# A node stage between attention layers as a pipeline over groups of seven blocks, and another order on ScalarE in the gated collects

## What was changed

Three things. The node stage becomes one pipeline: PE, ACT and DVE each walk turns t, and in a turn handle group t of the update ("n": product, leaky step, norm) and an earlier group of the queries and keys ("q"), while ScalarE takes the squares and two of the casts of the table. Its loop now holds layers 0 to 2, layer 3 is written out. The source table is split after the spread instead of before it, under a second `table_ready`. `project`, also used in five other places, has two buffers. In `gated`, ScalarE's two steps change places.

```diff
-                walk(nc, act, NS, [(0, raised), (1, mj)])
+                walk(nc, act, NS, [(1, mj), (0, raised)])
...
+        PROJ, NORM = (("q", 2), ("n", 0)), (("n", 1), ("q", 3))
+        PART, REST = (("z1", 2), ("k1", 4), ("z0", 1), ("k0", 3)), (("z", 2), ("k", 4))
...
             def project(src, k, w, n):
                 hold(pe, "pe", (x_ready, At.x + 1))
+                turned_rows(src, 0, 0, W96)
                 for j in range(NB7):
+                    r = j % 2
+                    if j + 1 < NB7:
+                        turned_rows(src, 1 - r, j + 1, W96)
+                    hold(pe, "pe", (proj_evac, At.proj + j + 1))
+                    if j > 1:
+                        hold(pe, "pe", (proj_out, At.proj + j - 1))
+                    product(r, k, w, n, (4 + 2 * r) * 512, P)
...
+            def nodes(i, update=True, queries=True):                      # TensorE
...
+                for t in range(NB7 + 3):
+                    for kind, g in n.pieces(t, *n.proj):
+                        if kind == "q":
+                            hold(pe, "pe", (normed, n.b_norm + nth(n.norm, "n", g)))
+                        turned_rows(z, 0 if kind == "n" else 1, g, W96 if kind == "n" else H)
+                    for kind, g in n.pieces(t, *n.proj):
+                        hold(pe, "pe", (proj_evac, n.b_proj + nth(n.proj, kind, g)))
...
+                            product(0, W96, ww_c[:, :], H, (4 + g % 2) * 512, H)
...
+                            product(1, H, wqk_c[:, :], W96, 6 * 512, P)
...
+            def nodes(i, gain, shift, update=True, queries=True):         # VectorE
...
+                for t in range(NB7 + 6):
+                    for kind, g in n.pieces(t, *n.norm):
...
+                        if kind == "n":
...
+                                do(dve.tensor_scalar(u, ps_n, 0.01, None, ALU.mult))
+                                do(dve.tensor_tensor(u, u, ps_n, ALU.max))
+                                dve.sem_inc(proj_out, 1)
+                                do(dve.tensor_tensor(u, u, group(z3, g, H), ALU.add))
...
+                            do(dve.tensor_reduce(nn_a[:, blk], u, AX.X, ALU.add))
+                            do(dve.scalar_tensor_tensor(u, bc7(nn_a[:, blk]), -1.0 / H, u, ALU.mult, ALU.add))
+                        else:
+                            dve.wait_ge(proj_mm, n.b_proj + nth(n.proj, kind, g))
+                            do(dve.tensor_reduce(ln_a[:, two].rearrange("p (b k) -> p b k", k=2), ps_q, AX.X, ALU.add))
+                            do(dve.scalar_tensor_tensor(yq4[:, blk], bc14(ln_a[:, two]), -1.0 / H, ps_q, ALU.mult, ALU.add))
+                            dve.sem_inc(proj_out, 1)
+                        dve.sem_inc(centred, 1)
...
+                    for kind, g in n.pieces(t, *n.norm):                  # reduce the squares that ScalarE made
...
+                    for kind, g in n.pieces(t, *n.norm):                  # root is there: scale, gain, shift
...
             def layer(l):
+                spread(l + 2, l * 3 + 2)
+                split(yq3[:, :, 0:H], tsk[:, :, :, 0:H], H, x_ring)
                 ones_col(tsk[:, :, :, H])
                 do(dve.memset(nmax[:, :], -BIG))
-                begin(map_a)
-                spread(l + 2, l * 3 + 2)
+                dve.sem_inc(table_ready, 1)
                 scores(l)
...
+            with dve.Fori(0, L - 1) as l:
...
+                layer(l)
+                query_weights(l + 1)
                 dve.sem_inc(x_ready, 1)
+                nodes(l + 1, lnew[:, 0:H], lnew[:, H:2 * H])
+                table_ends()
+                dve.sem_inc(table_ready, 1)
+                begin(map_a)
...
+            layer(L - 1)
+            dve.sem_inc(x_ready, 1)
+            nodes(L, lnew[:, 0:H], lnew[:, H:2 * H], queries=False)
```

More of the change, by code:

```diff
@@ L54 @@
 BT = P * C8
-LAYER_CHAIN = 51
+LAYER_CHAIN = 170
 PARAMS = 7 + 6 + 2 + 3 + 2 * 9 + 1
-LAST_X = 1 + 2 * L + 1 + 1 + 1 + 1 + 1
-LAYER_PROJ, LAYER_LN, LAYER_X = 2, 2, 2
+LAST_X = 1 + L + 5
 KPIECE = 10
@@ L128, in walk, with nth @@
         turn(n + u, n % W + u)
+def nth(order, kind, g):
+    at = [k for k, _ in order].index(kind)
+    turn = g + order[at][1]
+    return sum(min(max(turn - lag + (i <= at), 0), NB7) for i, (_, lag) in enumerate(order))
 def build(nc, a, out):
@@ L194, in build @@
         scratch = arena[:, scratch_at:scratch_at + NB * 2 * WK]
-        xt_sb = hot_t.bitcast(F32)[:, 0:NB7 * P]
+        xt = [hot_t.bitcast(F32)[:, r * NB7 * P:(r + 1) * NB7 * P] for r in range(2)]
         assert scratch_at + NB * 2 * WK <= main.at and 4 * 2 * ROW <= 4 * ROWG + 2 * ROW
@@ L204, in build @@
         ln_a, ln_b, ln_c, ln_d = (sb(f"ln_{c}", [P, 2 * NB]) for c in "abcd")
+        nn_a, nn_b, nn_c, nn_d = (sb(f"nn_{c}", [P, NB]) for c in "abcd")
         map_a = sb("map_a", [P, NS + 2 * U], I32)
@@ L231, in build @@
         vec = {n: sb("v_" + n, [P, H]) for n in ("gn", "bn", "gamma", "beta", "b1", "b2", "b3")}
-        lpar = sb("layer_vec", [P, L * 6 * H])
-        lcur = sb("layer_cur", [P, 6 * H])
+        lqk_all = sb("layer_vec_qk", [P, L * 4 * H])
+        lnew_all = sb("layer_vec_new", [P, L * 2 * H])
+        lnew = sb("layer_new", [P, 2 * H])
+        lqk = sb("layer_qk", [P, 4 * H])
         wqk = sb("wqk", [H, L * W96])
@@ L359, in build @@
         q = {n: sem("rank_" + n) for n in (
-            "sd", "t", "te", "mcp", "mx1", "mx2", "row", "look", "upd", "prod", "base", "eq", "rank", "slot",
-            "ea1", "ea2", "eat", "eate", "hid", "act", "g", "kept", "filled")}
+            "sd", "t", "te", "mcp", "mx", "row", "look", "upd", "prod", "base", "eq", "rank", "slot",
+            "ea", "eat", "eate", "hid", "act", "g", "kept", "filled")}
         ea_staged = [sem(f"ea_staged{u}") for u in range(U)]
@@ L395, in build, with group, node_piece, __init__ @@
         out_stored = sem("out_stored")
+        PROJ, NORM = (("q", 2), ("n", 0)), (("n", 1), ("q", 3))
+        PART, REST = (("z1", 2), ("k1", 4), ("z0", 1), ("k0", 3)), (("z", 2), ("k", 4))
+        GC = NB7 * H
+        def group(t, g, w):
+            return t[:, g * NB7:(g + 1) * NB7, 0:w]
+        def node_piece(o, w=H):
+            v = scratch[:, o * GC:o * GC + NB7 * w]
+            return v.rearrange("p (b k c) -> p b k c", k=2, c=H) if w == W96 else v.rearrange("p (b c) -> p b c", c=H)
+        u_n = [node_piece(r) for r in range(2)]
+        rest_z = [node_piece(2 + r) for r in range(2)]
+        rest_k = [node_piece(4 + r) for r in range(2)]
+        sq_n, sq_q = node_piece(6), node_piece(7, W96)
+        yq4 = yq[:, :].rearrange("p (b k c) -> p b k c", k=2, c=H)
+        class Node:
+            def __init__(self, i, update=True, queries=True):
+                self.update, self.queries = update, queries
+                first = isinstance(i, int) and i == 0
+                self.norm = tuple(o for o in NORM if o[0] == "n" or queries)
+                self.proj = tuple(o for o in PROJ if (o[0] == "n" and update) or (o[0] == "q" and queries))
+                self.out = tuple(o for o in NORM if (o[0] == "n" and update) or (o[0] == "q" and queries))
+                self.b_proj = NB7 if first else i * (2 * NB7)
+                self.b_norm, self.b_rest, self.b_part = i * (2 * NB7), i * (2 * NB7), i * (4 * NB7)
+                self.b_ln = i * (2 * NB7) + 1
+            def pieces(self, t, *kinds):
+                for kind, lag in kinds:
+                    if 0 <= t - lag < NB7:
+                        yield kind, t - lag
         def hold(eng, name, *waits):
@@ L448, in _ @@
                 par(vec[n][:, :], a[k].partition_broadcast(P))
-            lp = lpar[:, :].rearrange("p (l k c) -> p l k c", l=L, c=H)
-            for j, k in enumerate(("gq", "gk", "bq", "bk", "go", "bo")):
-                par(lp[:, :, j, :], a["L0_gnn_" + k].partition_broadcast(P))
+            for every, names in ((lqk_all, ("gq", "gk", "bq", "bk")), (lnew_all, ("go", "bo"))):
+                lp = every[:, :].rearrange("p (l k c) -> p l k c", l=L, c=H)
+                for j, k in enumerate(names):
+                    par(lp[:, :, j, :], a["L0_gnn_" + k].partition_broadcast(P))
             wq3 = wqk[:, :].rearrange("p (l c) -> p l c", l=L)
@@ L568, in _, with layer @@
                 sp.wait_ge(ht_stored[s], NS // 4 * 16)
-            with sp.Fori(0, L) as l:
+            def layer(l):
                 spread(l + 2, row_b)
@@ L573, in _ @@
                 walk(nc, sp, NS, [(0, load_node_hots(l * 3 + 4)), (2, load_edge_hots(hot_ea, l + 1))])
+            with sp.Fori(0, L - 1) as l:
+                layer(l)
+            layer(L - 1)
             walk(nc, sp, NS, [(0, load_rows(HM_C1, row_a, True)), (3, store_edge_hots(hot_eb, 1))])
@@ L656, in _, with layer @@
             gather(ed_g, ROWG, 0, 0, gt["mj"], 0)
-            with pool.Fori(0, L) as l:
+            def layer(l):
                 gather(ed_k, ROW, l * 2 + 1, l + 1, at["prod"], l * NS, l)
```

(158 more changed lines are left out.)

115 lines of the change are left out of this document (79 added, 36 removed).

## The program it belongs to

```python
gate = silu(edge_attr @ F1W + F1b) @ F2W + F2b + (ei * (ej @ adapt)).sum(-1)
msg  = gate * h[dst] * (cw * mj)[:, None]
h    = _ln(h + segment_sum(msg, src) / tot[:, None], gn, bn)
for i in range(4):
    Q = _ln(h @ Wq[i], gq[i], bq[i]);  K = _ln(h @ Wk[i], gk[i], bk[i])
    ...                                   # scores, softmax and sums over the edges of each node
    z = jnp.concatenate([h, aggi], axis=-1) @ Wu[i]
    z = jnp.where(z > 0, z, 0.01 * z)
    h = _ln(h + z, go[i], bo[i])
```

## Baseline

| | us |
|---|---|
| median of 2 runs | 18509.69 (18508.0 to 18511.39) |
| the profiled execution's own time | 18492.02 |
| its span | 18490.0 |
| mean granted TensorE clock | 0.682 |

### Profiler output for the unedited kernel

One profiled execution on the slowest core, in us unless ns is written; L12 is line 12 of the kernel. 1 busy time (PEld: TensorE's weight loads), 2 busy tenths in 40 slices (PEclk: granted clock), 3 DMA queues, 4 the chain that ended last, 5 costly groups with the idle time before them and its releaser, 6 DMA issues.

```text
span 18490.0 us, 657594 instructions
## 1 busy us (share of the span) xinstructions
PE 12946.3 (70%) x194380; PEld 10860.5 (59%) x194381; DVE 13367.0 (72%) x32592; ACT 7378.8 (40%) x22431; POOL 5793.5 (31%) x5353
## 2 busy tenths in 40 slices
PE   2999999154334887678876887588767576477675
PEld 1777778144334776566665766577656465466564
DVE  4777776656666797579866896679769565478864
ACT  0333332133333556445563556355653020056410
POOL 0777774611220133203330234113320413303113
PEclk9999999996556855595557655585555555595555
DMA  8222226336664788569883888478867534369744
GB/s 333 54 56 57 57 56 38 79 130 184 167 167 130 242 220 232 158 226 221 221 246 138 234 214 246 133 246 220 230 186 249 144 118 144 83 233 307 209 142 123
DMA packets 3886537, 3176.77 MB, mean 172 GB/s; under 512 B 2472820, under 2 KB 3258774, under 8 KB 3886350
## 3 DMA queue, kind: packets, MB, share of 16 engines
q1 hardware_dynamic: 2883486, 1490.02, 30.7%
q0 software_dynamic: 364096, 862.51, 17.0%
q10 hardware_dynamic: 638768, 821.84, 12.3%
HBM read 2026.60 MB, written 1144.88 MB: 172 GB/s over the span
## 4 chain that ended last, share of the span: by engine, by line
PE 27%; issue 8%; DVE 8%; another core or an unknown queue 2%; DMA 2%; DVEq 2%; ACT 2%; ACTq 0%; POOLq 0%; SPq 0%; POOL 0%
PE ps L1052 9%; PE ps L1088 7%; PE ps L1073 4%; PE ps L1129 3%; PE ps L1112 3%; DVE arena L1521 2%; DMA arena<-chunk_gated,idx_stage 2%; ACT arena L802 1%; PE ps L1036 1%; DVE arena L1537 1%; DVE arena L1411 1%; DVE arena L1507 1%; DVEq L106 1%; PE ps L1032 1%
## 5 line engine op out<-in xcount | busy, mean ns | idle before, releaser
L652 POOL DMA_INDIRECT arena<-chunk_keys,idx_stage x1820 | 1741.3, 957 | 6989.3 <-issue 2693.4
L1088 PE MATMUL ps<-arena 128*128 128x49 bf16 x56160 | 2776.5, 216 | 1597.1 <-DVE arena L1537 1218.6
L1052 PE MATMUL ps<-arena 128*128 x56160 | 3118.8, 208 | 1075.4 <-DVE arena L1507 646.0
L1052 PEld LDWEIGHTS ps<-arena 128*128 128x128 bf16 x56160 | 2666.8, 103 | 1527.8 <-issue 1377.0
L1088 PEld LDWEIGHTS ps<-arena 128*128 128x128 fp8e4 x56160 | 2469.8, 118 | 1811.4 <-issue 1751.8
L1073 PE MATMUL ps<-arena 128*128 x37440 | 1932.6, 209 | 1313.3 <-DVE arena L1507 735.8
L1073 PEld LDWEIGHTS ps<-arena 128*128 128x128 bf16 x37440 | 1670.7, 113 | 1626.8 <-issue 1542.7
L1507 DVE TENSOR_SCALAR arena<-arena,iota_row 128x1024 bf16<-128x1024 uint8 x2600 | 1988.5, 765 | 868.9 <-PE ps L1052 849.4
L780 ACT ACTIVATE arena<-ps 128x392 f32<-128x392 f32 (+1 forms) x3900 | 1712.3, 481 | 2021.5 <-PE ps L1052 2010.5
L1521 DVE TENSOR_TENSOR arena<-arena 128x392 f32<-128x392 f32 x2340 | 1324.5, 566 | 1240.3 <-PE ps L1088 489.2
L625 POOL DMA_INDIRECT edge_records<-arena x1600 | 2005.2, 1253 | 571.4 <-issue 442.9
(11 more groups left out here) (283 smaller groups left out, 18815.0 us busy)
## 6 DMA issues: line engine op xcount, KB each, us to landing
arena<-node_hot_a SPq DMA_DIRECT2D x2340, 256.0 KB
chunk_keys<-arena ACTq DMA_DIRECT2D x1820, 196.0 KB, 1.9
chunk_rows<-arena ACTq DMA_DIRECT2D x1040, 196.0 KB, 2.1
arena<-edge_hot_a SPq DMA_DIRECT2D x1560, 128.0 KB
chunk_gated<-arena ACTq DMA_DIRECT2D x520, 324.0 KB, 2.2
arena<-edge_records SPq DMA_DIRECT2D x1040, 160.0 KB
arena<-edge_records SPq DMA_DIRECT2D x520, 196.0 KB
arena<-edge_hot_b SPq DMA_DIRECT2D x780, 128.0 KB
```

Of the source, the lines that this page charges most:

```text
L652: pool.indirect_dma_start(out=arena[:, scratch_at + o * w:scratch_at + (o + 1) * w], out_offset=None, in_=tab, in_offset=bass.IndirectOffs ...
L1052: last = pe.matmul(psv[:, 2 * r + j // tpb, (j % tpb) * w:(j % tpb + 1) * w], ht4[:, s, j * P:(j + 1) * P], tab_d[:, bass.ds(b * (3 * 2 * ...
L1088: last = pe.matmul(psv[:, bank + r, 0:WK], he4j[:, s % 4, j, :], low_part(i, s, j), start=j == 0 and i == 0, stop=j == C8 - 1 and i == 2)
```

## Timing with the edit

Change in run time: -3.8%.

The changed kernel takes 17806.46 us (median of 2 runs, 17792.0 to 17820.92) against 18509.69 before: ratio 0.962, 95% interval 0.9579 to 0.9661. The profiled execution's span is 17790.3 us, mean granted TensorE clock 0.692.

The account below looks back on a forecast made before the run. The prediction saw time lost to VectorE idling for the weights' column in the first collect and to engines taking turns in the node stage; 340 us plus 360 us made 700 saved, so 17,810 us, range 17,670 to 18,040.

Parts of the forecast that it names:

- First collect: First gated collect: copying the weights' column first removes 1.3 us of VectorE idling in 260 chunks, about 340 us.
- The step of the argument that mattered: First gated collect: with the column copied first, the sums end near 4904.8 and VectorE asks for them at about 4906.
- Second collect: Second gated collect, 3.05 us a chunk: kept by VectorE, busy 89% of it, so nothing gained.
- Node stages between layers: Between a layer's sums and the next table: pipelining cuts about 186 us to about 103, three times, 250 us saved.
- The turn of the pipeline over groups of seven blocks: Pipelined node stage: 12.5 us a group with both parts, from VectorE passes of about 0.51 and 0.86 us.
- VectorE bounds the stage: Pipelined node stage: VectorE sets the pace at 12.5 us a group, TensorE needing some 10 us.
- First and last node stage: Node stages at both ends: the first should give 40 us, the last 20.
- The five other projections: Projections outside the node stages, now double-buffered: 10 us saved in each.
- The split of the source table: In the layers: the split moves behind the spread and stays about as exposed.
- Reload of ScalarE's function table between squares and roots: Node stages: 1.28 us a load, which with exposed handoffs of about 4 us a step leaves nothing saved.
- the slower alternative: Whole kernel: node stages save nothing, collect chunks gain nothing and cost 0.4 us: 18,600 us; slower given chance 0.01.

## Afterwards

### Why the prediction was right, and which of its steps missed

The prediction was 17,810 us in a range of 17,670 to 18,040; the measured time is 17,806. The main cause of the outcome is what it named first: in the gated collects ScalarE copied the weights' column only behind the next step's eight sums, and VectorE stood still for it. With nothing but that order changed, the kernel before took 347 us less (ratio 0.9812, interval 0.9796 to 0.9829). With nothing but that order put back, the changed kernel was 364 us faster than the kernel before, instead of 703. So the order is half of the gain. The other half is the node stage as a pipeline, 271 us over five stages by the traces, and smaller changes that partly cancel.

That the sum was met to 4 us is luck. The collect, the node stages and the ranking walk came out some 150 us worse than forecast, and the layers' edge loops, the second collect and the other projections some 150 us better.

- **First collect, 340 us forecast, 324 measured.** VectorE's wait for the copied column went from 1.62 us to 0.36 us in the steps looked at, and the mean step from 5.56 to 4.32 us. The step of the argument that mattered held: the sums now start later, yet VectorE needs them 1.6 us after their end, so the delay of the one cost nothing to the other.
- **Second collect, 0 forecast, 27 us measured with the order alone.** VectorE was busy for 89% of 300 us in its middle, and the prediction took that for the bound and expected nothing. VectorE's work stayed the same (694 and 692 us busy) and the collect still got shorter, so VectorE alone did not set its pace. The share of the DMA engines was 1.05 before (299 GB/s) and 1.08 after (309 GB/s). That the copied column, which also releases the gather's buffer, let the transfers start sooner fits these numbers and was not tested.
- **Node stages between layers, 250 us forecast, 212 measured.** The turn of the pipeline over groups of seven blocks was mis-sized, 14.48 us against 12.5. The durations of the single operations were right, 12.2 us together; the time between them, 2.3 us a turn, was left out. That VectorE bounds the stage was right: with two of its operations on the queries and keys left out, the turn fell by exactly their time, 1.78 us. The Trainium skill, in "VectorE: DVE Perf Modes", section "The TRN2 errata — SBUF-src ops pay a fixed extra latency per instruction", says that an operation from SBUF pays a fixed cost, put at about 150 cycles of 0.96 GHz. The rows agree: 2.61 us for 2352 elements and 0.51 for 336 give 1.04 ns an element and 0.16 us besides. By these rows cutting a pass in seven costs six times 0.16 us, and still VectorE's busy time in a stage stayed at 90 us (93 before), since ScalarE took the squares and two casts.
- **First and last node stage, 40 and 20 us forecast, 37 and 22 measured.** Right, though given without a working.
- **The five other projections, now with two buffers, 50 us forecast, 78 by the traces.** The first gave 12 us, the four behind the layers 66 together (with the second collect's 27 us taken off). The stretch that holds only the one behind the first convolution fell from 1054.7 to 1026.1 us. No run changed the projections alone.
- **The split of the source table, "about as exposed" behind the spread: wrong.** Behind its last step of the spread VectorE has some 18 us to wait for the others anyway, and the split, 10 us of its work, fits in; with the split of the source table put back ahead of the spread, a layer took 10 to 11 us more in that stretch.
- **The layers' edge loops, not in the sum at all: 95 us.** Some 42 of them are that split. Layer 3 is no longer in a loop: the kernel before with only that done took 44 us less (ratio 0.9978, interval 0.9969 to 0.9988), and its last edge loop took 607.8 us instead of 629.8; in the changed kernel that loop gained the same 22 us. A further 8 us a layer between the table and the scores are unexplained for the layers that are still in the loop.
- **The ranking walk, not in the sum either: 95 us the other way.** The ranking walk is a loop of 400 steps at the start of the kernel, in which TensorE was busy for 490 of 500 us, and the diff merges two pairs of its semaphores, so that the waits are on 2k+1 and 2k+2 instead of k+1. With nothing but this done to the kernel before, it was 87 us slower (ratio 1.0045, interval 1.0028 to 1.0062). The prediction gave these lines of the diff no term. The Trainium skill, in "Trainium Architecture — The Big Picture", "Inside one NeuronCore", gives 256 semaphores to a core, which may be a reason to merge some; no run here shows the number.
- **Reload of ScalarE's function table between squares and roots**, the core of the slower alternative: it did not happen. The node stage looked at has one load of 1.28 us, not one for each change between squares and roots. The stage's squares (0.48 and 0.76 us) and roots (0.30 us) keep VectorE waiting only before and behind the full turns, some 4 us in all.

### What to carry to other kernels

In a software pipeline the order of one engine's parts within a step is worth a look before any rewriting: a 0.2 us copy behind 1.9 us of work for a later step cost some 1.24 us in every step of the first collect. When an engine's parts are reordered, check that the part put back still ends before it is asked for. Read the bookkeeping lines of a diff as well: waits on 2k+1 and 2k+2 instead of k+1 in a loop that TensorE fills cost 0.24 us a step, and the last layer written out with constants gained 22 us in a loop of 260 steps. And compare the traces stretch by stretch even when the total agrees with the forecast, because errors of some 150 us in both directions had cancelled here.

### What the runs showed of the hardware

- Values of semaphore waits that have to be worked out in registers are not free. With one more register instruction a step on TensorE's queue (32 ns in the trace) a step of the ranking walk was 0.24 us longer; between two kernels on another chip it was 0.10 us. A layer written out with constants, instead of values that depend on a loop's register, ran one loop of 260 steps in 607.8 us instead of 629.8.
- Between two VectorE operations in a plain chain 0.03 us pass. Where VectorE raises a semaphore for another engine in between, it was 0.15 us in the stage whose waits are on constants and 0.15 to 0.23 us in the stages whose waits depend on a loop's register, though no engine was waited for (0.25 and 0.32 us where it raises two semaphores).
- ScalarE's squares and roots shared one load of its function table (1.28 us) in a node stage.
- Two chips gave the kernel before 18494.23 and 18623.26 us, 0.7% apart, so only runs beside each other were compared. Most of the difference is in the ranking walk, 2570.8 and 2654.4 us with the same instructions there.
